# Sixteen 512 KB loads split into pairs of 256 KB, with the casts shared by two engines

## What was changed

The first 16 loaded pieces (x pieces 0 to 7 and w_v pieces 0 to 7) are each loaded by two transfers of 128 x 512 float32, 256 KB, one contraction block each. For pieces 0 to 3 the order of issue is x first half, w_v first half, x second half, w_v second half. VectorE casts every first half and ScalarE every second half. The later x pieces keep whole transfers and whole casts. TensorE waits for the first halves before the even contraction block and for the second halves before the odd one; in the last step (p = 3) it waits after the first unit's even block.

```diff
-            for p in range(4):
-                load_x(p, p)
-                load_wv(p, 4 + p)
-            for p in range(4):
-                load_x(4 + p, 8 + p)
-            for p in range(4):
-                sy.wait_ge(a_xp, p + 1)
-                load_wv(4 + p, p)
+            def load_x_half(k, slot, h):
+                sl = slice(h * 512, (h + 1) * 512)
+                sy.dma_start(STG[slot][:, sl], xP_d[k, :, sl]).then_inc((q_xp, q_xh)[h][k], 16)
+
+            def load_wv_half(k, slot, h):
+                sl = slice(h * 512, (h + 1) * 512)
+                sy.dma_start(STG[slot][:, sl], wvP_d[k, :, sl]).then_inc((q_wv, q_wh)[h][k], 16)
+
+            for p in range(4):
+                for h in range(2):
+                    load_x_half(p, p, h)
+                    load_wv_half(p, 4 + p, h)
+            for p in range(4):
+                for h in range(2):
+                    load_x_half(4 + p, 8 + p, h)
+            for p in range(4):
+                sy.wait_ge(v_half, 2 * p + 1)
+                sy.wait_ge(a_half, 2 * p + 1)
+                for h in range(2):
+                    load_wv_half(4 + p, p, h)
...
-            def vblocks(us, p):
+            def vblocks(us, p, piece):
+                te.wait_ge(v_half, piece + 1)
                 if p < 3:
-                    for c in (2 * p, 2 * p + 1):
-                        for u in us:
-                            vmm(u, c)
+                    for u in us:
+                        vmm(u, 2 * p)
+                    te.wait_ge(a_half, piece + 1)
+                    for u in us:
+                        vmm(u, 2 * p + 1)
                 else:
                     for u in us:
                         vmm(u, 6)
+                        if u == us[0]:
+                            te.wait_ge(a_half, piece + 1)
                         vmm(u, 7).then_inc(t_v, 1)
...
                 for p in range(4):
-                    te.wait_ge(a_xp, p + 1)
-                    te.wait_ge(v_wv, p + 1)
-                    vblocks(range(0, 4), p)
+                    vblocks(range(0, 4), p, 2 * p + 1)
                     if p < 3:
                         warm(NFILL)
                 for p in range(4):
-                    te.wait_ge(v_xp, p + 1)
-                    vblocks(range(4, 8), p)
+                    vblocks(range(4, 8), p, 8 + p)
...
-            def cast_wv(k):                     # VectorE
+            def half_wv(k, slot):               # VectorE
                 h, p = divmod(k, 4)
+                c = 2 * p
                 ve.wait_ge(q_wv[k], 16)
-                ve.tensor_copy(
-                    WV[:, :].rearrange("p (c w) -> p c w",
-                                       c=ND)[:, 2 * p:2 * p + 2, h * 512:(h + 1) * 512],
-                    STG[4 + k][:, :].rearrange("p (c w) -> p c w", c=2)).then_inc(v_wv, 1)
+                ve.tensor_copy(WV[:, c * D + h * 512:c * D + (h + 1) * 512],
+                               STG[slot][:, 0:512]).then_inc(v_half, 1)
...
             for p in range(4):                  # order of VectorE
-                cast_wv(p)
-            for p in range(4):
-                cast_x(4 + p, 8 + p)
-                vevac(p)
-            for u in range(4, 16):
+                half_x(p, p)
+                half_wv(p, 4 + p)
+            for p in range(4):
+                half_x(4 + p, 8 + p)
+                vevac(p)
+            half_wv(4, 0)
+            for u in range(4, 8):
+                vevac(u)
+            for p in range(1, 4):
+                half_wv(4 + p, p)
+            for u in range(8, 16):
                 vevac(u)
...
             for p in range(4):                  # order of ScalarE
-                cast_x(p, p)
-            for p in range(4):
-                cast_wv(4 + p)
+                half_x(p, p)
+                half_wv(p, 4 + p)
+            for p in range(4):
+                half_x(4 + p, 8 + p)
+            for p in range(4):
+                half_wv(4 + p, p)
```

More of the change, by code:

```diff
@@ L131, in build_nc @@
     q_wv = [sem(f"q_wv{i}") for i in range(8)]
+    q_xh = [sem(f"q_xh{i}") for i in range(8)]
+    q_wh = [sem(f"q_wh{i}") for i in range(8)]
     q_bcol, q_bvb, q_v0b, q_bb, q_k0, q_qrow, q_qr, q_srow, q_sk = (
@@ L142, in build_nc @@
     t_lora, t_ct, t_pv, t_ffn = (sem(n) for n in ("t_lora", "t_ct", "t_pv", "t_ffn"))
-    v_init, v_xp, v_wv, v_v, v_nm = (
-        sem(n) for n in ("v_init", "v_xp", "v_wv", "v_v", "v_nm"))
+    v_init, v_xp, v_half, v_v, v_nm = (
+        sem(n) for n in ("v_init", "v_xp", "v_half", "v_v", "v_nm"))
     v_rl, v_y, v_ag1, v_weff, v_z, v_ag2 = (
         sem(n) for n in ("v_rl", "v_y", "v_ag1", "v_weff", "v_z", "v_ag2"))
-    a_wqk, a_wv, a_xp, a_qk, a_e2, a_sk, a_exp, a_ps = (
-        sem(n) for n in ("a_wqk", "a_wv", "a_xp", "a_qk", "a_e2", "a_sk", "a_exp", "a_ps"))
+    a_wqk, a_half, a_xp, a_qk, a_e2, a_sk, a_exp, a_ps = (
+        sem(n) for n in ("a_wqk", "a_half", "a_xp", "a_qk", "a_e2", "a_sk", "a_exp", "a_ps"))
     a_lora, a_ln1, a_r1, a_n1, a_x1b, a_ln2, a_r2, a_n2, a_out = (
@@ L163, in load_x @@
                 sy.dma_start(STG[slot][:, :], xP_d[k, :, :]).then_inc(q_xp[k], 16)
-            def load_wv(k, slot):
-                sy.dma_start(STG[slot][:, :], wvP_d[k, :, :]).then_inc(q_wv[k], 16)
+            def load_x_half(k, slot, h):
[4 more added lines that the diff above has]
+                sy.dma_start(STG[slot][:, sl], wvP_d[k, :, sl]).then_inc((q_wv, q_wh)[h][k], 16)
             for p in range(4):
-                load_x(p, p)
-                load_wv(p, 4 + p)
+                for h in range(2):
+                    load_x_half(p, p, h)
+                    load_wv_half(p, 4 + p, h)
             for p in range(4):
-                load_x(4 + p, 8 + p)
+                for h in range(2):
+                    load_x_half(4 + p, 8 + p, h)
             for p in range(4):
-                sy.wait_ge(a_xp, p + 1)
-                load_wv(4 + p, p)
+                sy.wait_ge(v_half, 2 * p + 1)
+                sy.wait_ge(a_half, 2 * p + 1)
+                for h in range(2):
+                    load_wv_half(4 + p, p, h)
             for h in range(2):
@@ L180, in _ @@
             for p in range(4):
-                sy.wait_ge(v_wv, p + 1)
+                sy.wait_ge(v_half, 2 * p + 2)
+                sy.wait_ge(a_half, 2 * p + 2)
                 load_x(8 + p, 4 + p)
             for p in range(4):
-                sy.wait_ge(v_xp, p + 1)
+                sy.wait_ge(v_half, 9 + p)
+                sy.wait_ge(a_half, 9 + p)
                 load_x(12 + p, 8 + p)
@@ L256, in qk @@
                 else:
-                    te.wait_ge(v_xp, 8)
+                    te.wait_ge(v_xp, 4)
                     te.wait_ge(a_qk, 4)
@@ L294, in vfirst @@
                 for p in range(4):
-                    te.wait_ge(v_xp, p + 1)
-                    vblocks(range(4, 8), p)
+                    vblocks(range(4, 8), p, 8 + p)
                 for p in range(4):
-                    te.wait_ge(a_wv, p + 1)
                     if p == 0:
[L300 to L309, removed]
+                        te.wait_ge(v_half, 13)
+                        for us in (range(8, 12), range(12, 16)):
+                            for c in (0, 1):
+                                if c == 1:
+                                    te.wait_ge(a_half, 13)
+                                for u in us:
+                                    if c == 0:
+                                        te.wait_ge(v_v, u - 7)
+                                    vmm(u, c)
                     else:
-                        vblocks(range(8, 16), p)
+                        vblocks(range(8, 16), p, 12 + p)
             def vunit(u):
@@ L428, in _ @@
             qk(1)
-            te.wait_ge(a_xp, 8)
+            te.wait_ge(a_xp, 4)
             vunit(16)
@@ L476, in _, with half_x @@
             ve.memset(EPSC[:, :], EPS / 4).then_inc(v_init, 1)
-            def cast_wv(k):
+            def half_wv(k, slot):
                 h, p = divmod(k, 4)
+                c = 2 * p
                 ve.wait_ge(q_wv[k], 16)
-                ve.tensor_copy(
-                    WV[:, :].rearrange("p (c w) -> p c w",
-                                       c=ND)[:, 2 * p:2 * p + 2, h * 512:(h + 1) * 512],
-                    STG[4 + k][:, :].rearrange("p (c w) -> p c w", c=2)).then_inc(v_wv, 1)
+                ve.tensor_copy(WV[:, c * D + h * 512:c * D + (h + 1) * 512],
+                               STG[slot][:, 0:512]).then_inc(v_half, 1)
+            def half_x(k, slot):
+                sc, p = divmod(k, 4)
+                c = 2 * p
+                ve.wait_ge(q_xp[k], 16)
+                ve.tensor_copy(XT[:, c * S + sc * 512:c * S + (sc + 1) * 512],
+                               STG[slot][:, 0:512]).then_inc(v_half, 1)
             def cast_x(k, slot):
@@ L640, in cast_wqk, with half_wv, half_x @@
                               WQS[:, 4 * h * WQ:4 * (h + 1) * WQ], AF.Copy).then_inc(a_wqk, 1)
```

(16 more changed lines are left out.)

## What the kernel has to compute

```
q = x @ w_q.T + b_q ; k = x @ w_k.T + b_k        # 129 wide
v = x @ w_v.T + b_v                              # 1024 wide
attn = softmax(q @ [k_0; k].T)                   # one extra key row
h = layernorm(x + (x + attn @ [v_0; v]))
W_eff = W + up_aux @ (lora_up @ (lora_down @ down_aux))
out = layernorm(h + h @ W_eff.T + b)
```

## Where the time went without the edit

| | |
|---|---|
| time, median of 3 | 289.25 us (288.73 to 293.25) |
| the profiled execution's own time | 289.62 us |
| span of its slowest core | 287.6 us (cores 283.9 to 287.6) |
| TensorE (PE) busy | 274.2 us, 95% of the span |
| VectorE (DVE) busy | 183.9 us, 64% |
| ScalarE (ACT) busy | 124.6 us, 43% |
| chain that ended last | PE 85%, DMA 5%, DVE 4% |

### Profiler output for the unedited kernel

The page is one execution under the profiler, slowest core; times in us unless marked ns, Lnnn a source line. Parts: engine busy times, 40 slices in busy tenths (PEclk is TensorE's granted clock), DMA queues, the critical chain, the costliest instruction groups (busy, mean ns, idle before and its releaser), DMA issues.

```text
span 287.6 us, 4371 instructions; the slowest of 8 cores (283.9 to 287.6 us)
## 1 busy us (share of the span) xinstructions
PE 274.2 (95%) x1316; PEld 118.4 (41%) x1316; DVE 183.9 (64%) x315; ACT 124.6 (43%) x203; POOL 167.6 (58%) x108
## 2 busy tenths in 40 slices
PE   7869999999999999999999999999999999999990
PEld 2324444443344443444444444444444444444450
DVE  0126319012867688797786877968778778654883
ACT  3211562132114423555644745547356564442463
POOL 0000000910499609999979779788697796978510
PEclk9997999999999999999999999999999999999997
DMA  6999999798299435265588387587687835531233
GB/s 166 298 316 339 318 346 329 95 141 130 22 296 344 77 73 111 59 90 146 155 136 206 90 187 192 100 219 128 141 215 77 214 109 109 148 103 34 44 150 147
DMA packets 63215, 47.45 MB, mean 165 GB/s; under 512 B 54070, under 2 KB 54074, under 8 KB 63192
## 3 DMA queue, kind: packets, MB, share of 16 engines
q1 hardware_dynamic: 57968, 40.27, 54.8%
q0 software_dynamic: 3008, 6.63, 10.7%
q10 hardware_dynamic: 2216, 0.28, 0.7%
HBM read 28.61 MB, written 8.40 MB: 129 GB/s over the span
## 4 chain that ended last, share of the span: by engine, by line
PE 85%; DMA 5%; DVE 4%; SPq 1%; DVEq 1%; issue 1%; ACT 1%; ACTq 0%
PE PB L394 39%; PE PB L270 18%; PE PB L407 14%; DMA stg<-wvP 5%; PE PB L365 5%; PE PB L263 2%; PE PB L261 2%; PE PB L368 2%; DVE ST L551 1%; DVE ring L548 1%; PE PB L384 1%; SPq L163 1%; DVEq L570 1%; PE PB L323 1%; SPq L166 1%
## 5 line engine op out<-in xcount | busy, mean ns | idle before, releaser
L394 PE MATMUL PB<-VH,pt 128*128 128x512 bf16 x512 | 113.5, 379 | 0.0
L394 PEld LDWEIGHTS PB<-VH,pt 128*128 128x128 bf16 x512 | 48.8, 98 | 60.3 <-issue 3.6
L270 PE MATMUL PB<-WV,XT 128*128 128x512 bf16 x256 | 59.5, 387 | 4.1 <-DVE WV L481 4.1
L407 PE MATMUL PB<-WEFF,x1t 128*128 128x512 bf16 x248 | 55.6, 379 | 0.0
L673 ACT ACTIVATE p<-PB,NM 128x2048 bf16<-128x2048 f32 x16 | 31.5, 1967 | 29.0 <-DVE NM L506 28.8
L497 DVE CAST VH<-PB 128x512 bf16<-128x512 f32 x32 | 21.1, 687 | 35.4 <-PE PB L270 35.4
L793 POOL TENSOR_TENSOR ring<-ring,VT 128x1024 f32<-128x1024 f32 x16 | 37.6, 2352 | 3.6 <-POOL VT L789 3.6
L270 PEld LDWEIGHTS PB<-WV,XT 128*128 128x128 bf16 x256 | 24.5, 99 | 36.8 <-issue 10.3
L801 POOL TENSOR_TENSOR ring<-ring,BB 128x1024 f32<-128x1024 f32 x16 | 37.7, 2353 | 2.7 <-POOL ring L798 0.5
L781 POOL TENSOR_TENSOR ring<-ring,BVB 128x1024 f32<-128x1024 f32 x16 | 37.7, 2354 | 0.3 <-POOL BVB L808 0.3
L502 DVE TENSOR_REDUCE M<-PB 128x1 f32<-128x2048 f32 x16 | 36.6, 2290 | 1.0 <-PE PB L368 1.0
(11 more groups left out here) (71 smaller groups left out, 198.5 us busy)
## 6 DMA issues: line engine op xcount, KB each, us to landing
stg<-xP SPq DMA_DIRECT2D x16, 512.0 KB, 17.1
out<-ring SPq DMA_DIRECT2D x15, 512.0 KB, 2.9
stg<-wvP SPq DMA_DIRECT2D x8, 512.0 KB, 14.6
ring<-x POOLq DMA_DIRECT2D x8, 512.0 KB, 9.7
ring<-x SPq DMA_DIRECT2D x8, 512.0 KB, 4.6
WEFF<-WT POOLq DMA_DIRECT2D x8, 256.0 KB, 10.4
WQS<-wqkP SPq DMA_DIRECT2D x2, 576.0 KB, 16.5
V0B<-v0b SPq DMA_DIRECT2D x1, 512.0 KB, 18.7
```

The costliest lines, as they stand in the source:

```text
L270: return te.matmul(bank(VBANK[u]), XT[:, c * S + t * 128:c * S + (t + 1) * 128], WV[:, c * D + n * 512:c * D + (n + 1) * 512], start=(c == ...
L394: ins = te.matmul(bank(4 + n), PT[i % 4][:, c * 128:(c + 1) * 128], VH[:, c * D + n * 512:c * D + (n + 1) * 512], start=(c == 0), stop=(c ...
L407: ins = te.matmul(bank(6 + n), X1T[i % 4][:, c * 128:(c + 1) * 128], WEFF[:, c * D + n * 512:c * D + (n + 1) * 512], start=(c == 0), stop= ...
```

## A guess before measuring

The prediction took the kernel to wait for the fourth w_v piece's load, then TensorE to be the path. Sum: 289.25 + 0.3 (landing) - 0.1 (cast) - 0.2 (matmul) = 289.2 us, range 287.0 to 291.8.

## Timing with the edit

Slower: a run takes 0.75% more time than it did.

The changed kernel took 291.62 us (median of 20 runs, 289.66 to 294.38) against 289.68 us for the kernel before in the same measurement. The ratio is 1.0075, 95% interval 1.0051 to 1.0099: slower by about 2.2 us. A few runs of the kernel before were far above the rest (up to 315.46 us); the ratio leaves such runs out.

What follows compares the result with a forecast made beforehand.

Steps and rivals of the forecast that it cites:

- The last landing should therefore stay, plus perhaps 0.3 us for smaller packets.: Fourth w_v piece, landing near 20 us: claimed unmoved, since bytes are unchanged and DMA engines full; 0.3 us added.
- The rival: Loads of split pieces: half-size packets move less per second; 15.06 us grown by a fifth gives 292.3 us; over 2% slower: 0.05.
- from there it is the path: TensorE from 20.99 us, after the fourth w_v piece is cast: 104 matmuls in 24.29 us without a gap.
- A gain of 0.1 us from the cast: After the last landing: ScalarE casts half a piece in about 0.6 us instead of VectorE a whole one in 0.69.
- 0.23 us from one matmul: Last step on TensorE: one of eight matmuls runs ahead of the second half, saving 0.23 us.
- The clock dip of 1.7 us: TensorE's granted clock, 0.54 then 0.89 after idling, costs about 1.7 us; expected to stay; without it about 287.4 us.

## Looking back

### Why the prediction was wrong

The forecast was no measurable change, 289.2 us. The kernel became slower by 0.75%: it took 291.62 us against 289.68 us. That still lies inside the stated range of 287.0 to 291.8 us, but the mechanism was not the one forecast. The main cause is that each split transfer reads 2 KB out of every 4 KB in memory, and that the loads came in later for it. (A piece is one load of 512 KB; in the change two of 256 KB.) By 20 us the load queue had brought in 4.68 MB per core, against 5.11 MB before and 5.09 MB in the whole change with each half piece packed in memory (mean of the cores). That packed version, in which nothing else differs, measured 0.9984 of the time before, against 1.0075. The split alone, with every cast as before, measured 1.0080; the shared casts alone measured 0.9943, a gain.

- **"The last landing should therefore stay, plus perhaps 0.3 us for smaller packets."** This is the step that failed. The load that TensorE waits for before it builds the bulk of v is the fourth w_v piece; its landing moved from 18.31 to 20.17 us, mean of the cores, so the term was 1.9 us. The 0.3 us had no row behind it. That the landing stays was argued from the DMA engines being full and the bytes being the same, but a full engine can move less: from 12 to 18 us core 3 moved 309 GB/s at a share of 1.04 before and 262 GB/s at 1.02 after. From 2 to 6 us it was 279 GB/s at 0.96 and 139 GB/s at 0.93; between the two stretches the change moved more than before (330 against 286 GB/s), which gave a part back.
- **The rival was named, with the wrong reason.** The prediction gave "packets of half the size move less per second" as the strongest way to a slower kernel, worth 3 us if the wait grew by a fifth. The direction was right. But packets of 2 KB from packed halves, with whole casts, brought the piece in at 18.49 us, so it was not the size of the packet. With each half given rows of its own, read for 2 KB of 4, the piece landed at 21.49 us (a single execution); so it was the skipping, and no second visit to a row is needed for it.
- **TensorE, once it has started the bulk of v: "from there it is the path".** Only half true. What is loaded behind the split pieces is late too: the last x piece landed at 50.77 instead of 48.06 us. GpSimd issues the loads of W behind its cast, 2.7 us later than before, and VectorE makes WEFF, the weights of the last product, from them. TensorE's waits for WEFF and for the first transposed scores, ahead of the main loop, grew from 0.6 to 1.2 us (mean of the cores; on core 0 the wait for WEFF went from 0.5 to 1.8 us). The start of q and k moved by 1.5 us, the start of the main loop by 2.3 us. The sum had no term for the 0.8 us between them.
- **A gain of 0.1 us from the cast and 0.23 us from one matmul.** Right in sign. With whole transfers the shared casts started q and k 0.75 us earlier (41.44 against 42.19 us, mean of the cores), 0.46 us without core 1, whose clock dipped in the kernel before. The time fell by 0.57%, interval 0.25% to 0.89%, more than the 0.3 us of the sum. In the change ScalarE casts the second halves of x and w_v one after the other, 0.63 us each, and the late loads take back more than the shared casts give: the times of the change and of the split alone, 1.0075 and 1.0080, do not differ beyond their intervals.
- **The clock dip of 1.7 us.** It was read from one core, and so was the landing near 20 us. In the kernel before, the fourth w_v piece landed at 20.06 us on that core and at 17.64 to 18.47 us on the other seven, which began the bulk of v about 2 us earlier, near 19 us. In the changed kernel it landed at 20.01 us on the slowest core and at 19.73 to 21.26 us on the others, so the loss came on the cores that the prediction had not read. Of all 8 cores only that core shows a granted clock below 1.00 between 21 and 45 us; core 1 and core 3 of the kernel before:

```profile
21.00:45.00 24.00, 24.00 (x104) 10.60 (x105) 10.21 (x17) 10.78 (x10) 0.00 (x0) 0.93 1.00 338
21.00:45.00 24.00, 24.00 (x112) 10.84 (x111) 12.47 (x20) 10.78 (x10) 0.00 (x0) 1.00 1.00 339
```

The expectation that the dip stays therefore meant little: in the changed kernel it is on another core (core 4, 0.93 in the same stretch), and the slowest core has none there (core 0, 1.00). The time without the dip was also added up 0.1 us too low: 289.2 less 1.7 is 287.5 us, not 287.4.

Two things stay open. Why skipped rows come in slowly, and why in some stretches and not in others, no run tells. And with packed halves the last x piece was still 1.0 to 1.3 us late, with the first load of W and the main loop about as late behind it, though the fourth w_v piece was late by 0.3 us at most. The traces show where that was lost: from 30 to 36 us, while the weights of q and k come in, the two packed kernels moved 274 and 278 GB/s, against 320 before and 322 with the transfers split but not packed (mean of the cores). Its cause is not known. With whole casts it left the packed version at 1.0043, so there packing gave back about half of the 0.80% of the split.

### What to carry to other kernels

Before a load is cut in two, look at what each part looks like in memory: halves cut by columns read every other stretch, halves cut by rows reach fewer partitions, and both cost more here than the earlier start gave. Packing each half in memory brought the first pieces back in time and took the change from 1.0075 to 0.9984, but the split alone only from 1.0080 to 1.0043. A transfer and its cast need not be cut alike: one 512 KB transfer with its two halves cast by two engines had the lowest ratio of all these kernels (0.9943). And when loads on one queue become later, follow everything behind them on that queue, to its last user; and read the rows on several cores before pricing a wait, since the slowest core of one execution may show a delay that the others do not have.

### What the runs showed of the hardware that was not expected

- Reading 2 KB of every 4 KB slowed the loads in some stretches and not in others. From 2 to 6 us the three kernels with skipped rows moved 124 to 130 GB/s (mean of the cores), against 212 and 213 with packed halves of the same size and 260 with whole rows of 4 KB in the kernel before. From 12 to 18 us the two that visit each row twice moved 255 GB/s against 308 before, and the one with padded rows 322. From 6 to 12 us all three moved as much as the kernel before or more (283 to 339 against 278).
- Transfers of 64 partitions moved 221 GB/s where those of 128 partitions moved 295 (core 3, 6 to 20 us), and made the kernel 3.0% slower, though each packet was a whole row of 4 KB.
- Halving the size of a transfer cost little in bytes moved while the queue was full: with packed halves of 256 KB and whole casts the load queue had brought in 5.06 MB per core by 20 us, with whole pieces of 512 KB 5.11 MB (sum of its packets of 1 KB and more in the traces, mean of the cores). The Trainium skill, "DMA: Bandwidth & Descriptors", section "Measured (HBM→SBUF, 128 partitions, SWDGE, issued from GpSimd)", advises transfers of 1 MiB and more for three quarters of the peak. For transfers queued back to back from SyncE this case shows nearly no difference between 256 and 512 KB by that moment, while 1 MiB was not run.
